# Ordering pieces of a background weight copy behind the landing of the block's own weights

**Profile.** One profiled execution on the slowest core, in us unless ns is written; L12 is line 12 of the kernel. 1 busy time (PEld: TensorE's weight loads), 2 busy tenths in 40 slices (PEclk: granted clock), 3 DMA queues, 4 the chain that ended last, 5 costly groups with the idle time before them and its releaser, 6 DMA issues.

```text
span 3965.6 us, 65520 instructions; the slowest of 8 cores (3923.6 to 3965.6 us)
## 1 busy us (share of the span) xinstructions
PE 3812.2 (96%) x25026; PEld 2176.7 (55%) x25026; DVE 1238.5 (31%) x1829; ACT 1476.1 (37%) x1681; POOL 569.3 (14%) x634
## 2 busy tenths in 40 slices
PE   6999999999998897899999999999999999999997
PEld 3333333333322443344677777777777777777743
DVE  3444444344336642333211111111111111111166
ACT  2999999999997310011011111111111111111113
POOL 1000000000014021000221221122222122211130
PEclk9999999999999998999999999999999999999998
DMA  9999999997078868984889889798797987987872
GB/s 160 110 113 113 111 112 112 111 112 86 1 138 106 155 76 102 121 112 101 230 296 279 298 258 302 261 281 294 267 296 259 276 296 268 288 284 255 256 222 85
DMA packets 105866, 753.91 MB, mean 190 GB/s; under 512 B 19120, under 2 KB 39632, under 8 KB 59600
## 3 DMA queue, kind: packets, MB, share of 16 engines
q0 software_dynamic: 89744, 705.11, 79.9%
q1 hardware_dynamic: 15824, 44.62, 3.1%
HBM read 1069.78 MB, written 183.02 MB: 316 GB/s over the span
## 4 chain that ended last, share of the span: by engine, by line
PE 80%; DMA 8%; ACT 4%; issue 2%; another core or an unknown queue 2%; DVE 2%; POOL 1%; ACTq 0%; DVEq 0%; SPq 0%; POOLq 0%
PE pb L502 28%; PE pb L480 14%; PE ps L334 7%; PE pb L353 7%; PE pb L357 5%; PE pb L442 4%; PE pb L415 4%; PE pb L316 4%; PE pb L420 4%; ACT es L897 3%; DMA ring<-wbf,widx 3%; PE pb L312 3%; DMA xT<-xt_in 1%; DMA slot_d<-zero_i 1%
## 5 line engine op out<-in xcount | busy, mean ns | idle before, releaser
L502 PE MATMUL pb<-xgT,ring 128*128 128x256 bf16 x11264 | 1287.0, 273 | 8.3 <-DMA ring<-wbf,widx 4.8
L502 PEld LDWEIGHTS pb<-xgT,ring 128*128 128x128 bf16 x11264 | 1100.6, 98 | 207.4 <-issue 11.7
L897 ACT ACTIVATE es<-ps,nm_s 128x1024 bf16<-128x1024 f32 x1024 | 1092.3, 1123 | 91.7 <-PE ps L334 83.5
L952 ACT ACTIVATE s1r<-pb 128x512 bf16<-128x512 f32 x352 | 210.1, 597 | 1584.5 <-PE pb L502 1584.5
L837 DVE TENSOR_TENSOR hr<-s1r,pb 128x512 bf16<-128x512 bf16 x352 | 242.1, 688 | 1525.8 <-PE pb L502 1525.8
L480 PE MATMUL pb<-ring,hr 128*128 128x512 bf16 x2816 | 665.1, 379 | 0.0
L1098 POOL DMA_INDIRECT ring<-wbf,widx x286 | 270.0, 944 | 1252.5 <-PE pb L480 1142.5
L334 PE MATMUL ps<-q_p,K_p 64*128 64x512 bf16 x2048 | 400.6, 386 | 21.4 <-ACT es L897 5.9
L480 PEld LDWEIGHTS pb<-ring,hr 128*128 128x128 bf16 x2816 | 275.5, 98 | 257.3
L353 PE MATMUL pb<-es,V_p 128*128 128x512 bf16 x1024 | 399.3, 390 | 2.7 <-ACT es L897 2.6
L357 PE MATMUL pb<-es,V_p 128*128 128x512 bf16 x1024 | 388.6, 379 | 2.2 <-DVE avs L575 2.2
(11 more groups left out here) (153 smaller groups left out, 1865.6 us busy)
## 6 DMA issues: line engine op xcount, KB each, us to landing
wbf<-wtab POOLq DMA_DIRECT2D x91, 1536.0 KB, 42.7
ybuf<-ystage SPq DMA_DIRECT2D x44, 512.0 KB, 5.7
xT<-xt_in POOLq DMA_DIRECT2D x8, 1024.0 KB, 36.6
acc<-xq POOLq DMA_DIRECT2D x16, 512.0 KB, 13.7
wg<-sgt POOLq DMA_DIRECT2D x8, 1024.0 KB, 19.3
wu<-sut POOLq DMA_DIRECT2D x8, 1024.0 KB, 34.6
wd<-sdt POOLq DMA_DIRECT2D x8, 1024.0 KB, 42.8
out<-outb SPq DMA_DIRECT2D x16, 512.0 KB, 2.7
```

The source lines that it names most:

```text
L502: mm = t.matmul(pb[2 * part + s % 2][:, fb * 256:(fb + 1) * 256], ring[ring_slot(k)][:, w0:w0 + 128], xgT[:, tl % 2, kc, :], start=(kc == ...
L897: s.activation(out=es[:, it % ESN, :], in_=ps[it % 2][:], func=AF.Exp, scale=0.125, bias=nm_s[:, hp % 2:hp % 2 + 1]).then_inc(exp_done, 1)
```

**Old kernel.**

| | us |
|---|---|
| median of 3 runs | 3963.71 (3959.78 to 3969.65) |
| the profiled execution | 3967.18 |
| its span on the slowest core (core 1) | 3965.6 |
| spans of cores 0 to 7 | 3940.1, 3965.6, 3956.6, 3923.6, 3956.9, 3948.3, 3962.8, 3937.8 |
| TensorE busy, core 1 | 3812.2 (96%) |
| GpSimd's DMA queue, share of 16 engines | 79.9% |
| six shared blocks, core 1 | about 1344 to 1884 |

**Computes.**

```python
x = _layernorm(x + attn(x, Wqkv, bqkv, Wo, bo))            # x: (4, 4096, 1024) f32, 16 heads
flat = x.reshape(-1, 1024)
out = _swiglu(flat, shared_gate, shared_up, shared_down)   # DFF = 4096
probs = jax.nn.softmax(flat @ router_w.T, axis=-1)
top_vals, top_idx = jax.lax.top_k(probs, 2)
top_vals = top_vals / (top_vals.sum(-1, keepdims=True) + 1e-09)
combine = jnp.sum(jax.nn.one_hot(top_idx, 7) * top_vals[..., None], axis=1)
for e in range(7):
    eo = _swiglu(flat, routed_gate[e], routed_up[e], routed_down[e])
    routed = routed + combine[:, e:e + 1] * eo
x = _layernorm(x + out + routed)
# _swiglu: jax.nn.silu(flat @ gate_w.T) * (flat @ up_w.T) @ down_w.T
```

**Change tried.** In all shared blocks but the first, GpSimd now waits for the landing of the block's `wd` before it orders the block's pieces. Nothing else is changed: the same bytes are moved by the same orders in the same sequence.

```diff
@@ -1044,6 +1044,8 @@
             if fq == 0:
                 g.wait_ge(attn_set, 2 * PAIRS * QCN)
             g.dma_start(out=wd[par][:], in_=sdt[:, 4 * fq:4 * fq + 4, :]).then_inc(wd_in[par], 16)
+            if fq >= 1:
+                g.wait_ge(wd_in[par], 16 * (fq // 2 + 1))
             convert(CONV_B + fq * (n_conv - CONV_B) // FA, CONV_B + (fq + 1) * (n_conv - CONV_B) // FA)
             if fq == 1:
                 g.wait_ge(zero_set, 2)
```

**Predicted.** TensorE was taken to bound the kernel nearly everywhere, stopping in the shared blocks only for late up weights (46.8 us on core 1). Up to 27 us there, less for other cores, made 21 us: 3943 us, range 3924 to 3964.

**Effect.** The edit hardly moved the run time (-0.23%).

| | before | after |
|---|---|---|
| median of the comparable executions, 13 each | 3966.68 us | 3956.88 us |
| ratio to before, 95% interval | | 0.9977, 0.9968 to 0.9985 |
| the profiled execution | 3967.18 us | 3952.05 us |
| span of the slowest core (core 1 in both) | 3965.6 us | 3950.5 us |
| six shared blocks, slowest core | 556.1 us (core 1) | 537.4 us (core 3) |

The change made the kernel 0.23% faster: about 9 us, less than half of the forecast 21. (Some executions have one die, cores 0 to 3 or 4 to 7, at a lower clock; the comparison leaves them out.) The traced execution of the kernel after is the fastest of its 13, 4.8 us under their median, so the two spans differ by more, 15.1 us. "Six shared blocks" is the time from the first matmul of the first shared block to the first of the routed stage, 1343.9 to 1900.0 us on core 1 before.

The account below looks back on a forecast made before the run.

Parts of the forecast that it names:

- wait less: Cores other than core 1 wait less for up weights, so the slowest core gains less than 27 us: 21 us.
- Pieces ordered later take time from weights ordered earlier: Shared blocks' DMA queue: later pieces take bandwidth; up weights landed in 18.8 us (first block), 28.8 (third), 73.4 (fourth).
- About 10 us less before the third block, and what remains is the late order: Third block's weights land about 10 us sooner; wait falls from 29.4 to about 19 us, left by the order at 1504.77.
- the forecast sum of 27: Core 1, shared blocks: up to 27 us gained from shorter waits before the third block and later ones.
- The waits before the fourth and fifth blocks go: Fourth block's weights land in about 42 us, not 73.4; most of its wait and the fifth's 3 us go.
- The copy and the sort slip: Slot write before the sort (1460.86 us) may slip a few us, moving the third block's weights; copy's end (near 1835) may slip.
- The strongest counter-case: Held pieces idle the nearly full queue; copy and next weights slip 10 us per block, ending near 3980 us; slower 0.07.

Follow-up runs that it names:

- the old order: The kernel before, whose GpSimd orders a block's pieces without waiting for its `wd` to land; median 3966.68 us with the stores in.
- the new order: The changed kernel, whose GpSimd waits for `wd` to land before ordering the pieces, against the kernel before; 0.9977 with the stores in.

**Why the prediction had the right direction and too large a size.**

**The main cause.** The time fell because TensorE no longer waits long for up weights that share the DMA queue with pieces of the copy (46.8 us of such waits on the slowest core before, none after); it fell by 9 us (ratio 0.9977) and not by 21 because a second loss takes over on half of the cores. While GpSimd orders its 32 indirect stores in the second shared block, ScalarE and VectorE, and with them TensorE, stop for 21 to 33 us in sum on the four cores of one die, before the change as after it. Before, that was mostly hidden: the third block's weights landed so late that the stopped cores (4 to 7 in that trace) lost little more than the others. The third block began at 1541 to 1551 us on them, at 1514 to 1545 on the rest. After, the weights are there at 1511 to 1523 us on the stopped cores (0 to 3 in this trace), but TensorE is not: the third block begins there at 1533 to 1542 us, and on the rest at 1508 to 1525. In each of the 13 comparable executions of the changed kernel the slowest core is one of cores 0 to 3. These average 3949.5 us and the others 3925.8 us; the stop itself was traced in one execution only. With the stores taken out, and GpSimd waiting in their place until TensorE is through with the second block's up products, the same averages are 3935.8 and 3932.1 us, and the change was worth 21 us (3967.7 to 3945.9, a ratio of 0.9948, give or take 0.0022); with the stores in, 9 us (0.9968 to 0.9985). The two intervals, 12 to 30 us and 6 to 13, just touch, so how much the stop costs is known only roughly. Earlier runs without the stores, in which every tile gathered the same token, differed by 11.5 us, but their time behind the shared blocks had grown by 5 to 77 us a core, which the change doesn't touch.

**The step that failed.** The forecast took the waits for weights to be the only loss in these blocks, on the strength of core 1, added up 27 us there, and allowed for the other cores only that they "wait less": 6 us off, for which it worked out nothing. They did not merely wait less; four of them lost their time elsewhere. Their rows of before named it: on core 6 TensorE waited 23.8 us on VectorE, and on core 5 the waits of 1345 to 1880 us were

```profile
PE pb L415 <- issue: 11.7, 6, 3.9
PE pb L442 <- issue: 9.5, 1, 9.5
PE pb L442 <- DVE acc L781: 7.0, 3, 3.2
```

with no wait for a transfer at all, and yet a span of 3948.3 us. A cause that takes nothing from a core can't be the one that brings it near the slowest. The 21 us had to be capped by what the stopped cores could give. Core 6 was within 3 us of the slowest before, and only its 13.6 us of waiting for weights could go. That the change measured 21 us without the stores is in part luck: that figure is known to 9 us either way.

**Pieces ordered later take time from weights ordered earlier: right.** With three pieces right behind them the third block's up weights took 28.8 us on core 1, without them 16.5 us; 18.8 had been forecast. The Trainium skill, "DMA: Bandwidth & Descriptors", section "Two DMAs through the same engine are not ordered", says that descriptors start in order within one queue of one engine but that nothing orders transfers across the 16 engines. The traces fit its second half: the weights, ordered first, did not have the queue to themselves until they had landed.

**About 10 us less before the third block, and what remains is the late order: right where no stop lay ahead.** On the four cores without a stop after the change that wait is 3.5 to 18.4 us, against the 19 forecast for core 1. Core 1 itself had the stop and no wait. Its six blocks took 21.2 us less (556.1 to 534.9), under the forecast sum of 27, since 26.2 us of the stop stand where 46.8 us of waits were. Its span fell by 15.1 us only: the first shared block began 3.9 us later, and the time behind the blocks was 2.2 us longer.

**The waits before the fourth and fifth blocks go: right.** No core has one after. The fourth block's landing took 51.4 us rather than the 42 forecast, which cost nothing, because the weights were ordered 14 us earlier, not later.

**The copy and the sort slip: wrong on core 1.** The sort's stores began at 1456.7 instead of 1460.9 us, and the copy was done at 1817.7 instead of 1835.8 us. Over the eight cores its last piece landed 7.5 us earlier in the mean; on core 3 alone it came later, by 5.9 us. The routed weights are needed later than the 1860 us assumed, at 1900.0 us on core 1. The strongest counter-case, that held pieces idle the queue and every block slips by 10 us, did not come. On core 1 the stretch from the third block's order to the end of the copy took 315.0 instead of 331.0 us for the same bytes, and the core's DMA engines were busy for 95% of it instead of 87%. That is no general gain: to the landing of the last piece the eight cores took 311.1 instead of 315.5 us in the mean, two of them 4.1 and 6.5 us longer. Why they differ is not shown.

**Which part of the change brings the gain.** With the new wait in the second block alone the kernel took 1.0007 of before (0.9989 to 1.0026): that part brings nothing that can be told from zero. With the new wait from the third block on, the third block's up weights landed 12.8 to 21.9 us after their order and no core waited before a later block; two executions, 3963.5 and 3970.2 us, ran below the median of before on that chip, 3977.9. Without an interval this is a sign, not a proof.

**What to carry to other kernels.**

Before you sum up a wait on the slowest core, list on every core what its engines lose in that stretch; a gain ends where the first core with another loss becomes the slowest. Two losses can hide each other: here taking away either alone showed nothing or little (the stores out of the old order: 1.0003; the new order with the stores in: 0.9977), and both together half a per cent (0.9951). When background transfers share a queue with transfers that are waited for, try ordering them once those have landed, if they have time to spare: here the copy ended 65 us before the routed stage began (1817.7 and 1882.7 us on core 1).

**What the runs showed of the hardware.**

- **The stop during the indirect stores.** All four profiled kernels with the 32 stores show it on the four cores of one die and not on the other die, in sum 21 to 39 us a core, in gaps that begin after the first store and before the third block's weights are all ordered; the four kernels without them show it on no core (0.5 us at most). Which die it is differs between kernels, cores 4 to 7 before and 0 to 3 after. The stores, with the wait for their landing, cause it; how is not shown. On cores with the stop the trace also holds fewer updates of semaphores by DMAs from 1445 to 1503 us, 87 to 146 a core against 418 to 576 on the others, where the 32 stores alone make 512. The Trainium skill, "NOTIFIC — the notification-queue block", section 7.1, says that the internal pipeline of the block that records events holds back its producers rather than lose a record. That would join a stop and a burst of events, but the missing updates don't fit a block that loses nothing, and no run here took the recording away.
- **Its name in the profile.** The same stop is called "DVE hbuf", "DVE acc" or "issue", by whatever the engine stood in front of. Only the timeline, by the place in the middle of a block, showed that these lines are one loss.
- **Gathers of one and the same row go with a slower routed stage.** Without the stores and with all lists zero the kernel in the old order took 1.0093 of before; with lists of different tokens, 1.0003. On core 6 the gathers (`xg`) landed 12.3 us after their order in the former and 7.6 us in the latter (medians). On core 6 of the former TensorE waited for the ring of routed weights, 1900 to 3950 us:

```profile
PE pb L502 <- DMA ring<-wbf,widx: 32.2, 16, 4.7
PE pb L502 <- DMA ring<-wtab,widp: 8.0, 1, 8.0
```

  where core 6 of the kernel before has 3.3 and 3.1 us in these two lines. The row that is read again and again is that of the gather, yet TensorE lost this time waiting for the weights beside it.
